# Key and query weights loaded first from two queues, and the products of the first cross-attention woven between its groups

**Profile.** One profiled execution on the slowest core, in us unless ns is written; L12 is line 12 of the kernel. 1 busy time (PEld: TensorE's weight loads), 2 busy tenths in 40 slices (PEclk: granted clock), 3 DMA queues, 4 the chain that ended last, 5 costly groups with the idle time before them and its releaser, 6 DMA issues.

```text
span 267.7 us, 5175 instructions; the slowest of 8 cores (262.2 to 267.7 us)
## 1 busy us (share of the span) xinstructions
PE 243.7 (91%) x1447; PEld 182.5 (68%) x1456; DVE 156.4 (58%) x527; ACT 162.2 (61%) x543; POOL 90.1 (34%) x111
## 2 busy tenths in 40 slices
PE   6899968998899989997999989997999978989996
PEld 2749834785658855795668764794668645749996
DVE  1223457973599448973599448963698443435332
ACT  1145704995589765995599666994699564632110
POOL 3071044940198005930296007910395000000000
PEclk9556997999999999999999999999999999999887
DMA  5999999993003300060004100050000000000000
GB/s 116 242 310 352 354 322 325 319 310 128 4 2 115 123 0 2 0 238 0 2 2 174 63 0 1 16 223 0 0 5 1 2 0 0 1 4 0 2 0 10
DMA packets 5118, 25.23 MB, mean 94 GB/s; under 512 B 716, under 2 KB 1868, under 8 KB 4258
## 3 DMA queue, kind: packets, MB, share of 16 engines
q1 hardware_dynamic: 5090, 24.90, 28.5%
HBM read 24.83 MB, written 0.07 MB: 93 GB/s over the span
## 4 chain that ended last, share of the span: by engine, by line
PE 41%; issue 33%; DVE 15%; ACT 4%; POOL 3%; DMA 2%; SPq 0%; DVEq 0%; POOLq 0%; ACTq 0%
PE ps L612 6%; PE ps L437 4%; PE ps L486 4%; DVE rot_cos L879 3%; PE ps L622 3%; PE ps L513 3%; PE ps L584 3%; PE ps L443 2%; DVE turned L916 2%; DVE rot_sin L892 2%; DMA wkv_a<-in_wkv_a 2%; PE ps L495 2%; PE ps L454 2%; POOL rstd L803 2%; PE ps L594 1%
## 5 line engine op out<-in xcount | busy, mean ns | idle before, releaser
L818 POOL TENSOR_TENSOR rnorm<-sumsq,minus_half 128x4 f32<-128x4 f32 x48 | 49.0, 1023 | 34.9 <-DVE sumsq L899 34.6
L720 ACT ACTIVATE probs<-ps,row_min 128x128 f32<-128x128 f32 (+1 forms) x128 | 38.4, 355 | 7.1 <-DVE row_min L927 7.0
L803 POOL TENSOR_TENSOR rstd<-safe_var,minus_half 128x1 f32<-128x1 f32 x10 | 5.6, 556 | 96.4 <-DVE safe_var L971 56.5
L437 PE MATMUL ps<-wqkv,x_shift_t 128*128 128x256 f32 x96 | 31.1, 417 | 2.7 <-DVE rot_cos L879 1.5
L927 DVE TENSOR_REDUCE row_min<-ps 128x2 f32<-128x256 f32 (+1 forms) x64 | 25.0, 391 | 11.9 <-PE ps L486 8.9
L408 PE MATMUL ps<-warm 128*128 128x512 bf16 x94 | 28.1, 403 | 1.6 <-DVE warm L1052 1.2
L486 PE MATMUL ps<-keys_t,queries_t 128*128 128x256 f32 x96 | 29.3, 387 | 0.3 <-ACT keys_t L710 0.3
L811 POOL TENSOR_TENSOR rot_cos<-rot_cos,rot_sin 128x256 f32<-128x256 f32 x36 | 27.1, 753 | 6.2 <-DVE rot_sin L892 5.3
L513 PE MATMUL ps<-values,probs_t 128*128 128x65 f32 x192 | 28.6, 272 | 0.0
L728 ACT ACTIVATE probs_t<-ps 128x256 f32<-128x256 f32 (+1 forms) x64 | 24.5, 383 | 6.6 <-PE ps L495 5.7
L683 ACT ACTIVATE squares<-ps 128x256 f32<-128x256 f32 x48 | 18.6, 387 | 15.8 <-PE ps L437 15.3
(11 more groups left out here) (144 smaller groups left out, 462.4 us busy)
## 6 DMA issues: line engine op xcount, KB each, us to landing
wqkv<-in_wqkv SPq DMA_DIRECT2D x6, 1536.0 KB, 25.7
wqkv<-in_experts SPq DMA_DIRECT2D x8, 768.0 KB, 6.4
wo_w<-in_wo_w SPq DMA_DIRECT2D x6, 853.0 KB, 19.5
wqo_a<-in_wqo_a SPq DMA_DIRECT2D x2, 512.0 KB, 10.1
w_full<-in_w_full SPq DMA_DIRECT2D x6, 128.0 KB, 24.7
row<-in_row SPq DMA_DIRECT2D x1, 578.0 KB, 10.9
wkv_a<-in_wkv_a SPq DMA_DIRECT2D x1, 576.0 KB, 5.8
const<-in_const SPq DMA_DIRECT2D x1, 332.0 KB, 5.9
```

Source lines behind the costliest of these rows:

```text
L437: pe.matmul(ps[:, QK + g % 2, 0:2 * GD], x_shift_t[:], wqkv[:, l % SLOTS, 2 * GD * g:2 * GD * (g + 1)], start=True, stop=True).then_inc(qk ...
L720: act.activation(probs[:, n % 2, h, 0:keys], found, ACT.Exp, bias=row_min[:, n % 2, h:h + 1], scale=-1.0).then_inc(p_sb, 1)
L818: pool.tensor_tensor(rnorm[:, m % 2], sumsq[:, m % 2], minus_half[:], ALU.pow).then_inc(rn_sb, 1)
```

**Starting point.**

| what | before |
| --- | --- |
| median of 3 timed runs | 270.79 us (268.78 to 271.11) |
| the profiled execution, its own time | 269.45 us |
| its span, slowest core (core 4) | 267.7 us |
| spans of all eight cores | 262.2 to 267.7 us |
| PE busy, share of the span | 243.7 us, 91% |
| DVE, ACT, POOL busy | 156.4, 162.2, 90.1 us |

**Task.**

```python
def _L0_xattn_ref(q, kv, Wq, Wk, Wv, Wo, bo):   # q = layernorm(x), kv = c
    ...
    qh = (q @ Wq).reshape(B, N, NUM_HEADS, HEAD_DIM).transpose(0, 2, 1, 3)
    kh = (kv @ Wk).reshape(B, M, NUM_HEADS, HEAD_DIM).transpose(0, 2, 1, 3)
    vh = (kv @ Wv).reshape(B, M, NUM_HEADS, HEAD_DIM).transpose(0, 2, 1, 3)
    scores = jnp.einsum('bhnd,bhmd->bhnm', qh, kh) * scale
    attn = jax.nn.softmax(scores, axis=-1)
    out = jnp.einsum('bhnm,bhmd->bhnd', attn, vh)
    out = out.transpose(0, 2, 1, 3).reshape(B, N, INNER)
    return out @ Wo + bo
```

**Patch.** The key weights are loaded apart from the value weights and from those of the second cross-attention. Half of the query weights, the identity and the value weights are issued by ScalarE; the other half, the output weights and the rest by SyncE. `cross_keys_values` is gone: its products have become steps of the plan, whose times are no longer evenly spaced. Twelve warming products at the start and two before the queries become nine at the start and six behind the transposed tokens. The keys and values of the second cross-attention are made in the first local block's feed-forward, and GpSimd's head mask follows in the second local block.

```diff
+HALF = INNER // 2
...
-WARM = {"start": 12, "queries": 2, "drain": 2, "first_norm": 8, "residual": 2, "norm": 3, "gelu": 2, "second_norm": 11,
+WARM = {"start": 9, "keys": 6, "drain": 2, "first_norm": 8, "residual": 2, "norm": 3, "gelu": 2, "second_norm": 11,
         "second_queries": 1, "second": 1, "expert_norm": 7}
...
-    "project": evenly(-2600, 1600), "mask": evenly(-10, 1600), "scores": evenly(0, 1600),
-    "transpose_probs": evenly(1400, 1600), "weigh_values": evenly(2420, 1600),
-    "transpose_heads": evenly(3690, 1600), "output": evenly(5080, 1600),
-
-    "copy_qk": evenly(-1823, 1600), "exponent": evenly(803, 1600), "copy_probs": evenly(1808, 1600),
-    "copy_heads": evenly(4419, 1600),
-
-    "minimum": evenly(450, 1600), "invert_sums": evenly(3040, 1600), "divide_heads": evenly(3244, 1600),
+    "turn_tokens": (4600,),
+    "project_keys": (5600, 6670),
+    "project_values": (8210, 8424),
+    "project": (6456, 7740, 7996, 10601, 10857, 12012, 12268, 14505),
+    "mask": (7525, 9276, 10386, 11797, 13134, 13549, 14825, 16270),
+    "scores": (7526, 9277, 10387, 11798, 13135, 13550, 14826, 16271),
+    "transpose_probs": (10133, 11584, 12921, 13863, 15040, 16057, 17401, 18412),
+    "weigh_values": (11156, 12493, 14077, 15308, 16539, 17770, 19001, 20232),
+    "transpose_heads": (13349, 14719, 15736, 16967, 18626, 19492, 20660, 21464),
+    "output": (15843, 17074, 18198, 18733, 19599, 20767, 21571, 22158),
+    "copy_input": (4973,),
+    "copy_keys": (6733, 8701),
+    "copy_values": (9491, 10237),
+    "copy_qk": (7063, 8316, 8530, 11466, 11638, 12803, 13936, 15840),
+    "exponent": (9031, 11006, 12343, 12975, 14108, 14846, 16826, 17286),
+    "copy_probs": (10728, 12065, 13435, 14568, 15562, 16548, 17882, 18892),
+    "copy_heads": (13764, 15306, 16377, 18160, 19171, 19866, 21034, 21837),
+    "gates": (17000,),
+    "copy_odd_keys": (6733, 7803),
+    "minimum": (8193, 10493, 11928, 12374, 13711, 14126, 16414, 16847),
+    "invert_sums": (11851, 13188, 14772, 16003, 17234, 18465, 19696, 20927),
+    "divide_heads": (12154, 13401, 14985, 16216, 17447, 18678, 19909, 21140),
+    "constants": (17001,),
+    "bias": (18900,),
...
             load(resid[:], t["x"], loaded["x"])
             load(ctx_t[:], t["ctx_t"], loaded["ctx"])
-            load(wkv_a[:], t["wkv_a"], loaded["ctx"])
-            load(const[:], t["const"], loaded["const"])
+            load(wkv_a[:, 0:INNER], t["wkv_a"][:, 0:INNER], loaded["ctx"])
+            load(wqo_a[:, 0, HALF:INNER], t["wqo_a"][:, HALF:INNER], loaded["wq_b"])
+            load(wqo_a[:, 1, :], t["wqo_a"][:, INNER:2 * INNER], loaded["wo_a"])
+            load(row[:], t["row"].partition_broadcast(P), loaded["row"])
+            load(const[:, P:], t["const"][:, P:], loaded["const"])
             load(small[:], t["small"], loaded["small"])
-            load(wqo_a[:, 0, :], t["wqo_a"][:, 0:INNER], loaded["wq_a"])
-            load(row[:], t["row"].partition_broadcast(P), loaded["row"])
-            load(wqo_a[:, 1, :], t["wqo_a"][:, INNER:2 * INNER], loaded["wo_a"])
+            load(wkv_a[:, 2 * INNER:], t["wkv_a"][:, 2 * INNER:], loaded["wkv_c"])
...
-            def cross_keys_values():
-
+            def turn_tokens(blk, i):
+                landed(pe, "ident")
+                transpose_tokens(0, normed, ln_out, LN_A + 1)
+                keep_warm("keys")
+
+            def project_keys(blk, a):
                 landed(pe, "ctx")
-                for j in range(H // 2):
-                    mm = pe.matmul(ps[:, S + j // 4, (j % 4) * P:(j % 4) * P + CTX], wkv_a[:, j * P:j * P + P], ctx_t[:],
-                                   start=True, stop=True)
+                for j in range(4):
+                    at = (4 * a + j) * P
+                    mm = pe.matmul(ps[:, S + a, j * P:j * P + CTX], wkv_a[:, at:at + P], ctx_t[:], start=True, stop=True)
                 mm.then_inc(ka_ps, 1)
+
+            def later_keys_values():
+
+                landed(pe, "wkv_c")
                 at = 2 * INNER
-                pe.matmul(ps[:, XT, P:P + CTX], wkv_a[:, at:at + P], ctx_t[:], start=True, stop=True).then_inc(kc_ps, 1)
-                pe.matmul(ps[0:CTX, T, 0:P], ctx_t[:], wkv_a[:, at + P:at + 2 * P], start=True, stop=True)\
+                pe.matmul(ps[:, PT, 0:CTX], wkv_a[:, at:at + P], ctx_t[:], start=True, stop=True).then_inc(kc_ps, 1)
+                pe.matmul(ps[0:CTX, QK, 0:P], ctx_t[:], wkv_a[:, at + P:at + 2 * P], start=True, stop=True)\
                     .then_inc(vc_ps, 1)
-                landed(pe, "const")
-                transpose_tokens(0, normed, ln_out, LN_A + 1)
-                for j in range(2):
-                    mm = pe.matmul(ps[0:CTX, PT + j, :], ctx_t[:], wkv_a[:, INNER + j * 512:INNER + j * 512 + 512],
-                                   start=True, stop=True)
-                mm.then_inc(va_ps, 1)
...
+                    if g == G // 2:
+                        landed(pe, "wq_b")
...
             def project_values(blk, b):
 
+                if blk == 0:
+                    landed(pe, "wv_a")
+                    at = INNER + b * VD
+                    pe.matmul(ps[0:CTX, PT + b, :], ctx_t[:], wkv_a[:, at:at + VD], start=True, stop=True).then_inc(va_ps, 1)
+                    return
...
-                if blk == 0 and g == 0:
-                    pe.wait_ge(ka_sb, 4)
+                if blk == 0 and g < VB:
+
+                    pe.wait_ge(ka_sb, g + 1)
+                    pe.wait_ge(ka_odd_sb, g + 1)
...
                 n, keys = G * blk + g, KEYS[blk]
                 if n >= 1:
                     pe.wait_ge(pt_sb, n)
+                else:
+
+                    pe.wait_ge(va_sb, 1)
...
-                elif n == 0:
-                    pe.wait_ge(vc_sb, 1)
-                elif blk == 0:
+                elif blk == 0 and n > 0:
                     pe.wait_ge(ht_sb, n)
...
                 if n == 0:
 
-                    pe.wait_ge(kc_sb, 1)
+                    pe.wait_ge(xt_sb, 1)
...
                 if l < DEPTH - 1:
                     pe.matmul(ps[:, NEXT_XT, 0:P], local[:], ident, start=True, stop=False)
+                if l == 0:
+                    later_keys_values()
                 keep_warm("norm", Y)
                 pe.wait_ge(ln_out, LN_F + l + 1)
                 pe.transpose(ps[:, S, 0:P], shifted[:], ident).then_inc(fx_ps, 1)
                 keep_warm("gelu", Y)
                 pe.wait_ge(fx_sb, l + 1)
+                if l == 0:
+
+                    pe.wait_ge(vc_sb, 1)
+                    pe.wait_ge(kc_sb, 1)
...
 
             pe.wait_ge(warm_sb, 1)
             keep_warm("start")
-            cross_keys_values()
-            keep_warm("queries", QK + 1)
             attention(0)
             keep_warm("first_norm")
             transpose_tokens(1, local, ln_out, LN_L + 1)
-            pe.wait_ge(const_sb, 3)
+            pe.wait_ge(const_sb, 4)
...
+            def load(dst, src, semaphore):
+                act.dma_start(dst, src).then_inc(semaphore, 16)
+
+            def copy_input(blk, i):
+                copy_tokens(0)
+
+            def copy_keys(blk, a):
+                act.wait_ge(ka_ps, a + 1)
                 act.wait_ge(zero_sb, 1)
-                for a in range(2):
-                    act.activation(*keys_copy(a, 0), ACT.Copy).then_inc(ka_sb, 1)
-                copy_tokens(0)
+                act.activation(*keys_copy(a, 0), ACT.Copy).then_inc(ka_sb, 1)
+
+            def gates_tanh(blk, i):
                 landed(act, "row")
                 act.activation(tgate[:], gates, ACT.Tanh).then_inc(tanh_sb, 1)
-                act.wait_ge(va_ps, 1)
-                for a in range(2):
-                    act.activation(values_a[:, 8 * a:8 * a + 8, 0:HD],
-                                   ps[0:CTX, PT + a, :].rearrange("p (h d) -> p h d", h=8), ACT.Copy).then_inc(va_sb, 1)
+
+            def later_keys():
                 landed(act, "small")
                 act.wait_ge(kc_ps, 1)
-                act.activation(keys_c[:], ps[:, XT, P:P + CTX], ACT.Identity, bias=bk_c).then_inc(kc_sb, 1)
...
             def copy_values(blk, b):
+                if blk == 0:
+                    act.wait_ge(va_ps, b + 1)
+                    act.activation(values_a[:, VH * b:VH * b + VH, 0:HD],
+                                   ps[0:CTX, PT + b, :].rearrange("p (h d) -> p h d", h=VH), ACT.Copy).then_inc(va_sb, 1)
+                    return
...
                 if l == 0:
-                    landed(act, "small")
+                    later_keys()
...
-            cross_keys_values()
+            load(const[:, 0:P], t["const"][:, 0:P], loaded["ident"])
+            load(wqo_a[:, 0, 0:HALF], t["wqo_a"][:, 0:HALF], loaded["wq_a"])
+            load(wkv_a[:, INNER:2 * INNER], t["wkv_a"][:, INNER:2 * INNER], loaded["wv_a"])
             attention(0)
...
-            pool.wait_ge(kc_sb, 1)
-            pool.tensor_tensor(head_keys_c[:], keys_c[:].unsqueeze(1).to_broadcast([P, H, CTX]),
```

(82 more changed lines are left out.)

**Outcome.** Faster: a run takes 1.1% less time than it did.

With the change the kernel takes 265.62 us (median of 12 runs, 264.07 to 268.70), against 268.79 us before (median of 12, 267.79 to 271.11). The ratio is 0.9888, with a 95% interval of 0.9858 to 0.9919: 3.0 us faster. Now and then, whatever the kernel, an execution runs slower, mostly with one die of the chip at a lower granted clock, and the ratios are taken over the other executions alone. The profiled execution took 264.51 us; its slowest core, core 6, spans 262.7 us, and all eight span 256.6 to 262.7 us. Over the 12 executions, none to three of the eight cores spanned less than 258 us, and the time is always that of the slowest.

A forecast was written before the change was run, and what follows sets the result against it. Up to 35.8 us it took TensorE, at half clock most of that time, to bound the kernel. Terms 7 + 1.9 + 1 = 9.9 us off 270.8 us gave 261 us, range 254.5 to 267 us.

The forecast's parts named there:

- The keys at about 6 us, 1.5 us earlier: At the start: key weights no longer share a 576 KB load, so the keys come at about 6 us, 1.5 us earlier.
- the way to the other side: Start: second-queue loads delay key weights, half clock lasts 7 us longer, GpSimd delays block two; about 275 us, chance slower 0.03.
- The idle gap before the keys is filled, so the fall is shorter: 7 us sooner: First cross-attention: warming and a transpose fill TensorE's gap before the keys, shortening its half-clock stretch; output 7 us sooner.
- 11 us for a clock that never falls: First cross-attention: if TensorE's clock never fell, the stage would end near 24.7 us, 11 us sooner.
- the serial stage at 19.7 us: First cross-attention before the change: work counted at full clock, 17.2/2 + 11.1 = 19.7 us.
- 1.9 us more: Before the first local block: DVE's write of local returns from 2.28 to 0.35 us as GpSimd's work moves; 1.9 us saved.
- 1 us of a second fall: Before the first local block: a shorter gap may save 1 us of a second clock fall.

**Why the prediction was right in direction and wrong in size.**

It said faster, 261 us, a gain of 9.9 us. The kernel is 3.0 us faster, at 265.6 us. The main cause of the small gain: in the changed kernel the key weights land later than before, not earlier. TensorE waits for them with nothing to do, as it did before, and on seven of eight cores its clock falls to half for 10 to 14 us, in the very stage that was shortened. With that wait filled by 12 more products of zeros, and nothing else changed, the kernel was 3.0% faster than before (0.9703, interval 0.9604 to 0.9802) instead of 1.1%. This ratio is of two executions; two more were slower, at 263.74 and 264.27 us, and all four lie 4.2 to 9.1 us below the 268.48 us of the kernel before.

- "The keys at about 6 us, 1.5 us earlier", because their load is smaller: this step failed, and no row of the old trace had given the 6 us. They start at 7.7 to 10.0 us, 9.79 us on the slowest core, against 7.4 to 8.7 us before, 7.56 us on its slowest. The load had shrunk from 576 to 256 KB, but six more loads of 64 to 578 KB were issued beside it by 4.1 us, from two engines. On core 0 some 1,450 KB had moved when 340 KB would have done. With the value weights and all loads behind the key weights held until these had landed, the keys started at 6.4 to 7.6 us, and the kernel was 2.4% faster than before (0.9757, 0.9698 to 0.9816). The Trainium skill, DMA: Bandwidth & Descriptors, section Issuing engines are not separate DMA queues, says that transfers started by different engines interleave on the same 16 DMA engines; by that rule a second queue brings no bandwidth. The trace agrees as far as it goes: on core 0 the DMA share was 0.92 to 1.17 in each window from 4 to 9 us, with loads of both engines under way. The prediction named this as the way to the other side, and gave it 3%.
- "The idle gap before the keys is filled, so the fall is shorter: 7 us sooner": this step failed too. It is the term that carried the sum, and it was too large by a factor of three to six. The first output came 1.1 us sooner from slowest core to slowest core (35.78 to 34.71 us), and 2.3 us sooner at the median of the cores (34.6 to 32.3 us). From first keys to output the slowest core took 24.9 us instead of 28.2 us, and 2.2 of these 3.3 us went into the later keys. The prediction took the gap ahead of the keys as closed; it was 1.0 to 2.8 us, as long as the 1.1 to 2.5 us before. So the clock still fell, and the longest stretch at half clock went from 20 to 14 us. The one core without a gap kept the full clock and had its output at 27.1 us, 8.7 us before the 35.78 us of the old kernel, where the prediction had named 11 us for a clock that never falls. In this execution that reached one core of eight, and the time is that of the slowest. The Trainium skill, TensorE: Matmul & The Clock Gate, Part 1, says that the throttled state is the default and activity releases it; the traces agree at the start, where products of zeros come every 0.43 us at first and every 0.22 us later. But on core 6 the clock stayed at 0.50 from 20 to 24 us while TensorE was recorded busy for 4.00 of 4.00 us, so busy time in the record is not by itself enough.
- The idle gap as the only cause of the fall: incomplete. With 14 more warming products at the start the kernel before had no wait ahead of its keys, TensorE was busy 4.00 of 4.00 us, and its clock still fell at 12 to 14 us on four cores; on two more it fell behind later waits of 1.04 and 2.05 us, and on two it held. That gained only 0.5% (0.9952, 0.9910 to 0.9995). At full clock the stage took 22.2 us from keys to output in the serial order, and 18.6 to 19.4 us in the woven one. So weaving, new loads and the products taken out are worth 2.8 to 3.5 us together where the clock is full; the prediction had put the serial stage at 19.7 us, since it halved the whole stretch at half clock, waits included. What lets the clock go in the serial order on some cores, and whether the woven order holds it better, was not isolated.
- "1.9 us more" from DVE's write of local: seen (2.28 to 0.35 us, and the step from the first output to block 1 is 2.0 us shorter), but not kept. The moved mask meets DVE's last step on the turned queries and keys in the second block, 2.47 us instead of 0.42 us, and that block takes 31.56 us instead of 29.65 us. The mask moved alone in the kernel before gave 0.9970 (0.9938 to 1.0002). The prediction said that part may be lost there and counted nothing for it; the loss was 1.9 us, all of the gain.
- "1 us of a second fall": held, a little smaller. Five cores of the kernel before had a second low stretch between 38 and 46 us, none of the changed kernel had one up to 50 us, and block 1 is 0.5 to 0.8 us shorter on the cores compared. It comes from moving the mask: with the mask moved alone in the kernel before, no core had the second fall either.

**What to carry to other kernels.**

A load that gates the start was made early here by what was not issued beside it, and not by its own smaller size: count the bytes that have moved when it lands. Read the clock of every core: the core that waited 2.2 us here was 5.5 us slower over the stage than the one that did not wait, beyond its later start, and one core in eight is enough to keep the time long. GpSimd's mask slowed the DVE operation beside it to over 2 us at the old place and at the new one; price the neighbour at the new place before the gain at the old one is booked.

**What the runs showed that was not expected.**

- The record of the granted clock reads 1.00 from the start of each execution until its first change, even where the array runs at half. With the first loads on one queue, eight key products took 1.99 us on a core recorded at 1.00, and 1.11 us on cores that were at full clock. Without the six warming products two more cores did the same (1.98 and 1.99 us, recorded 1.00). Durations of like products have to be read beside it.
- TensorE busy for 4.00 of 4.00 us did not keep the clock up: in the kernel before with 14 more warming products it fell at about 13 us on one core, amid fp32 products (0.60 in the window from 12 to 16 us).
- The slowest core need not be the typical one: in the profiled execution with the wait filled, six cores spanned 256.2 to 256.7 us and two 261.0 and 261.9 us, and the time was that of the two.
- Reaching the second block early has its own price: the core of the changed kernel whose clock stayed full in the first stage took 33.03 us for that block, against 31.56 us on core 6. TensorE's clock was 0.95 over it there, and TensorE waited up to 1.8 us at once for DVE's step on the turned queries and keys.
